# A decoder layer on eight cores: ScalarE's weight passes twice as wide, and seven steps of the loop at other places

## The chip, the cores and the metric

The kernel runs on the 8 cores of one Trainium2 chip, one program on every core, with no exchange between the cores. The time is that of the slowest core, in microseconds (us) of the device. A core has five engines that run their own instruction streams in order: TensorE (PE, its weight loads PEld), VectorE (DVE), ScalarE (ACT), GpSimd (POOL) and SyncE (SP, which here only issues transfers). An instruction that waits holds back all that is queued behind it on its engine.

## The reference

One post-norm decoder layer on x of 4 x 256 x 256 and a context of 4 x 256 x 128, in float32:

```python
x = layernorm(x + mamba(x))       # 512 channels, 16 states, conv of 4 taps, gate, output product
x = layernorm(x + x_m)            # x_m = x @ softmax((ctx Wq + bq)(ctx Wk + bk)^T)^T
x = layernorm(x + bitlinear(silu(bitlinear(x, W1)), W2))   # 256 -> 1024 -> 256
```

The state recursion of `mamba` is `h = dA_t * h + dBu_t`, `y = sum over n of h * C_t`, with `dA = exp(-exp(A_log) * dt)` and `dBu = dt * B * hs`. `bitlinear` rounds each row of its input to 255 levels by the row's largest magnitude, and its weight to -1, 0, 1 by the mean magnitude m of the whole weight: `wq = clip(round(w / m), -1, 1) * m`.

## The kernel before

Each core computes 128 rows of the output and, for the recursion, also the 128 tokens ahead of them (`T` = 256 columns). The 512 channels lie in 4 chunks of 128 partitions; the 16 states are taken in pairs, so the recursion is 32 **steps**: step s is chunk s // 8 and states 2 (s % 8) and the one after. One loop over `SLOTS` (0 to 35) is written out on every engine, and each engine runs through it at its own pace, held by semaphores.

In a step, ScalarE makes the two decays of a pair (`decays`, L734, two exponentials of 255 columns). TensorE makes the input terms of a step in one of four PSUM banks (`input_terms`, L463, four matmul rows a step) for the states but the last pair of a chunk; for that pair (steps 7, 15, 23, 31) GpSimd makes them in SBUF (`ub`, L883) from a broadcast row `Bb` that a transfer brings. VectorE runs the recursion over 2 x 256 columns in one instruction (`scan_states`, L1050), GpSimd multiplies the new states by C (`apply_c`, `hc`, L895), and TensorE adds them over the states (`sum_y`, L483, four steps behind). The rings between them: ScalarE may be 12 steps ahead of the scans, TensorE's input terms 4, the states are kept for 8.

Between those instructions, at slots that four tables name (`PE_AT`, `ACT_AT`, `POOL_AT`, `DVE_AT`), the engines do the rest of the layer. At slot s an engine first does its part of the recursion (VectorE that of step s - 1), then what the tables put there. What matters here:

- **u**: `dt_times_hs` of chunks 2 and 3 on VectorE (L1012), transposed by TensorE (`u_transpose(2)`, L411) and copied by ScalarE (`read_uT(2)`, L676) for the input terms from step 16 on. TensorE's `skip_term(1)` at slot 12 uses the same bank as `u_transpose(2)` and waits for that copy.
- **q and k**: TensorE's `query_key` (L379), then two additions of a bias by VectorE (`read_qk`, L999 and L1000), TensorE's `energy` (L387), VectorE's maximum of a row (`energy_max`, L1021), ScalarE's `exp_energy` (L686, slot 17) and VectorE's `inverse_sum` (L1026, slot 17, ahead of scan 17), which waits for the exponentials.
- **Weights**: of each weight (2,048 columns in SBUF), the magnitudes are summed, of w1 by VectorE (`abs_w1`, four pieces of 512), of w2 by ScalarE (`abs_w2`, L703, four pieces of 512). TensorE sums over the partitions (`sum_weights`, L444), VectorE takes the mean and its reciprocal (`weight_mean`, L1032 and L1034), and ScalarE makes the levels in two passes over each piece, `scale_weights` (L712) and `sign_weights` (L721). The first `scale_weights` of a weight waits for that weight's reciprocal. All of w1's and the scaling of w2 are in the loop, the four sign passes of w2 behind it, after a table load and ahead of `read_q` (L744).
- **w1's constant**: `step_of_w1` on GpSimd (L907, `wback`), one column, behind the last `apply_c`; it is read when the feed-forward part scales its rows.

Bank 7 of PSUM is used in turn by `qk`, `wsum1`, `wsum2` and others; a use starts when the one ahead of it in the list has been read.

Of the kernel before, what the change touches and what calls it, by code (L numbers as in the profile page):

```python
# [23 lines left out]
P = 128  # L24
CORES = 8
B, L, H = 4, 256, 256
# [6 lines left out]
STEPS = DC * PAIRS  # L33
# [16 lines left out]
V_BQ = V_BDT + DC  # L50
V_BK, V_PREFIX, V_ALL = V_BQ + 1, V_BQ + 2, V_BQ + 3
BC_ROWS = 2 * N

ACT = mybir.ActivationFunctionType
AX = mybir.AxisListType
# [9 lines left out]
    ["dt1", "uT2", "y1", "y3"],  # L65
    ["bc", "y0", "y2", "acc0"],
    ["dt0", "gate", "energy", "vT", "acc1"],
    ["dt2", "uT1", "qk", "wsum1", "wsum2", "zT0", "attT", "zT1", "zT2", "wg", "zT3", "qT", "down"],
]
BANK = {name: bank for bank, names in enumerate(BANK_USES) for name in names}  # L70
TURN = {name: turn for names in BANK_USES for turn, name in enumerate(names)}
# [9 lines left out]
LAG_Y = 4  # L81
SLOTS = range(0, STEPS + LAG_Y)

PE_AT = {"vG": STEPS + 1, "v": STEPS + 2, "gate": 3, "uT": {3: 1, 10: 2}, "qk": 8, "wsum1": 11, "energy": 12, "zT": {18: 0, 25: 1, 28: 2},
         "wsum2": 15, "add_z": {21: 0, 27: 1, 30: 2}, "attT": 22, "wg": 31}
ACT_AT = {"gate": 5, "uT": {4: 1, 11: 2}, "zT": {19: 0, 26: 1, 29: 2}, "ex": 17, "attT": 24,
          "w2_abs": {9: 0, 10: 1, 12: 2, 13: 3}, "scale": ({15: 0, 16: 1, 18: 2, 20: 3}, {24: 0, 25: 1, 27: 2, 28: 3}),
          "sign": ({17: 0, 19: 1, 21: 2, 22: 3}, {})}
POOL_AT = {"ssum": 18}
DVE_AT = {"u": {7: 2, 8: 3}, "w1_abs": {1: 3}, "g2": 6, "qk": 9, "w1_mean": 12, "energy": 13, "z": {12: 0, 20: 1, 27: 2},  # L90
          "ssum": 17, "w2_mean": 16, "vT": STEPS - 1}
POOL_LEAD = 3
LOW_PAIRS = 1
HIGH_PAIRS = 7
PIECES = 4

WARM_UP = 8
WAIT_FILL = (2, 2)
# [3 lines left out]
def decoder_layer(nc, xT_d, win_d, vec_d, ident_d, wx_d, wing_d, wbc_d, wdt_d, ctxT_d, wqk_d, wnat_d, woutT_d,  # L102
                  w1_d, w2_d, c_d, b_d, out_d):
    with ExitStack() as ctx:
        def sb(name, shape, dt=F32):
            return ctx.enter_context(nc.sbuf_tensor(name, shape, dt))
# [7 lines left out]
        vec = sb("vec", [P, V_ALL])  # L114
# [12 lines left out]
        vT = sb("vT", [P, HK, M])  # L127
        w1f = sb("w1f", [P, HK * F])
        w2f = sb("w2f", [P, FK * H])
        w1q = sb("w1q", [P, HK, F], BF16)  # L130
        w2q = sb("w2q", [P, FK, H], BF16)
# [22 lines left out]
        u = sb("u", [P, DC, T])  # L154
        uT = sb("uT", [P, DC, 2, P])

        gth = sb("gth", [P, DI])
        g2 = sb("g2", [P, DI])
        qk = sb("qk", [P, 2, H])
        ex = sb("ex", [P, HK, H])  # L160
        nmax = sb("nmax", [P, HK])
        ssum = sb("ssum", [P, HK])
# [5 lines left out]
        h = sb("h", [P, H_RING, 2, T])  # L168
        hc = sb("hc", [P, HC_RING, 2, M])
        z = sb("z", [P, DC, P])  # L170
        zT = sb("zT", [P, DC, M])

        wsum = sb("wsum", [P, 2 * PIECES])
        wmean = sb("wmean", [P, 2])
        winv = sb("winv", [P, 2])

# [15 lines left out]
        qT = sb("qT", [P, HK, M], BF16)  # L192
# [34 lines left out]
        h_ready, hc_ready, y_summed = sem("h_ready"), sem("hc_ready"), sem("y_summed")  # L227
        wabs_ready, winv_ready = [sem("w1_abs_ready"), sem("w2_abs_ready")], sem("winv_ready")
# [13 lines left out]
        def read(name):  # L242
            return bank_read[BANK[name]]

        def bank(name):
            return banks[BANK[name]][:, :]

        def wait_full(eng, name):
            eng.wait_ge(full(name), TURN[name] + 1)
# [13 lines left out]

            wait_read(eng, f"dt{min(c, 2)}")

        def piece(tile, i):
            size = tile.shape[1] // PIECES
            return slice(i * size, (i + 1) * size)

        def inputs(step):  # L270
# [44 lines left out]
        def _(pe):  # L315
# [119 lines left out]

            def sum_weights(i):

                name, lo, hi = f"wsum{i + 1}", i * PIECES, (i + 1) * PIECES
                pe.wait_ge(wabs_ready[i], PIECES)
                wait_free(pe, name)  # L440
                if i == 0:
                    pe.wait_ge(tiles_ready, 1)
                for at in range(lo, hi):
                    mm = nc.tensor.matmul(bank(name)[:, 0:1], mean_of[:, :], wsum[:, at:at + 1], start=(at == lo),  # L444
                                          stop=(at == hi - 1))
                mm.then_inc(full(name), 1)
# [182 lines left out]
        def _(act):  # L629
# [64 lines left out]
            def read_wg():  # L694
                wait_full(act, "wg")
                nc.scalar.copy(wout2[:, 1, :], bank("wg")[:, 0:H]).then_inc(read("wg"), 1)

            def abs_w2(i):

                if i == 0:  # L700
                    act.wait_ge(ld["w2"], 16)
                at = PIECES + i
                nc.scalar.activation(w2q[:, :, :].rearrange("p k h -> p (k h)")[:, piece(w2f, i)], w2f[:, piece(w2f, i)],  # L703
                                     ACT.Abs, accum_out=wsum[:, at:at + 1]).then_inc(wabs_ready[1], 1)

            def scale_weights(which, i):
# [7 lines left out]
            def sign_weights(which, i):  # L714

                tile, out, done = ((w1f, w1q[:, :, :].rearrange("p k f -> p (k f)"), w1q_ready),
                                   (w2f, w2q[:, :, :].rearrange("p k h -> p (k h)"), w2q_ready))[which]
                if which == 0 and i == 0:
                    act.wait_ge(tiles_ready, 1)
                act.wait_ge(wscaled_ready[which], i + 1)  # L720
                nc.scalar.activation(out[:, piece(tile, i)], tile[:, piece(tile, i)], ACT.Sign,  # L721
                                     bias=nround[:, 0:1]).then_inc(done, 1)
# [15 lines left out]
            def read_z(c):  # L738
                wait_full(act, f"zT{c}")
                nc.scalar.mul(zT[:, c, :], bank(f"zT{c}")[:, 0:P], 0.5).then_inc(read(f"zT{c}"), 1)  # L740
# [47 lines left out]
            for s in SLOTS:  # L788
                if s < STEPS:
                    decays(s)  # L790
                if s in ACT_AT["uT"]:
                    read_uT(ACT_AT["uT"][s])
                if s == ACT_AT["ex"]:
                    exp_energy()
                if s == ACT_AT["gate"]:
                    gate_tanh()
                if s == ACT_AT["attT"]:
                    read_att()
                if s in ACT_AT["w2_abs"]:
                    abs_w2(ACT_AT["w2_abs"][s])  # L800
                for which in range(2):
                    if s in ACT_AT["scale"][which]:
                        scale_weights(which, ACT_AT["scale"][which][s])
                    if s in ACT_AT["sign"][which]:
                        sign_weights(which, ACT_AT["sign"][which][s])
                if s in ACT_AT["zT"]:
                    read_z(ACT_AT["zT"][s])
            read_wg()
            read_z(DC - 1)
            nc.scalar.preload_act_table_set("silu_and_others")  # L810
            for i in range(PIECES):
                sign_weights(1, i)
            read_q()
# [8 lines left out]
        def _(pool):  # L822
# [80 lines left out]

            def step_of_w1():

                pool.wait_ge(winv_ready, 1)
                link(nc.gpsimd.tensor_scalar(wback[:, :], wmean[:, 0:1], EPS / 127.0, 1.0, ALU.mult, ALU.mult))  # L907

# [31 lines left out]
        def _(dve):  # L940
# [53 lines left out]
                    a = nc.vector.tensor_scalar(diag_B[:, half, n, :], ident[:, :], bc[:, half, n:n + 1], None, ALU.mult)  # L994
                a.then_inc(diag_low_ready, 1)

            def read_qk():
                wait_full(dve, "qk")
                nc.vector.tensor_scalar(qk[:, 0, :], bank("qk")[:, 0:H], vec[:, V_BQ:V_BQ + 1], None, ALU.add)  # L999
                nc.vector.tensor_scalar(qk[:, 1, :], bank("qk")[:, H:2 * H], vec[:, V_BK:V_BK + 1], None,  # L1000
                                        ALU.add).then_inc(read("qk"), 1)

            def abs_w1(i):
                if i == 0:
                    dve.wait_ge(ld["w1"], 16)
                nc.vector.tensor_reduce(wsum[:, i:i + 1], w1f[:, piece(w1f, i)], AX.X, ALU.add,
                                        apply_absolute_value=True).then_inc(wabs_ready[0], 1)

            def dt_times_hs(c):
# [137 lines left out]
            first_B_diagonals(1)  # L1147
            dt_times_hs(1)
            read_uT0()
            for i in range(PIECES - 1):  # L1150
                abs_w1(i)
            for s in SLOTS:
                if 0 <= s - 1 < STEPS:
                    scan_states(s - 1)
                if s == STEPS:
                    last_apply_c()
                if s == DVE_AT["energy"]:
                    energy_max()
                if s == DVE_AT["g2"]:
                    gate_silu()  # L1160
                if s == DVE_AT["ssum"]:
                    inverse_sum()
                if s == DVE_AT["w1_mean"]:
                    weight_mean(0)
                if s == DVE_AT["w2_mean"]:
                    weight_mean(1)
                if s in DVE_AT["u"]:
                    dt_times_hs(DVE_AT["u"][s])
                if s == DVE_AT["qk"]:
                    read_qk()  # L1170
                if s in DVE_AT["w1_abs"]:
                    abs_w1(DVE_AT["w1_abs"][s])
                if s == DVE_AT["vT"]:
                    read_vT()
                if s in DVE_AT["z"]:
                    apply_gate(DVE_AT["z"][s])
# [53 lines left out]
```

## Time and profile before

| | us |
|---|---|
| three runs: median (lowest, highest) | 83.11 (81.77, 90.37) |
| the profiled execution | 82.95 |
| its span on the slowest core, core 3 | 81.2 |
| spans of the other cores | 78.3 to 80.6 |
| core 3, busy: PE, DVE, ACT, POOL | 70.2, 61.7, 59.2, 45.0 |
| core 3, first scan starts, last scan ends | 20.50, 63.55 |

A profile is of one execution on core 3. Times in it are us from the span's start. A row of the timeline merges neighbours of one kind: start, length to the end of the last one, engine, line, operation, output <- inputs, shapes, count, and in brackets the engine's idle time ahead of it. The lengths overlap, since the next instruction starts before the one ahead has ended: what one costs its engine is the distance to the next start.

### The profile page before, as it was taken

Reading aid. Unit: us, or ns where it says so; the run is one execution under the profiler, and the core shown is the slowest. Engines: PE = TensorE matmul, PEld = TensorE weight load, DVE = VectorE, ACT = ScalarE, POOL = GpSimd, SP = SyncE. Lnnn points to the kernel's source line nnn. Section 1 sums busy time; section 2 is a strip of 40 time slices with the busy share of each in tenths; the row PEclk is TensorE's granted clock in tenths of the full one; section 3 lists DMA queues with packets and bytes.
Section 4 is the critical chain, followed back from the end, with each engine's and each line's share of the span. In section 5 each row is a group of like instructions: output and inputs, shape, how many; then the busy total and the mean of one; then the engine's idle time right before and its main releaser. Section 6 shows DMA issues by size and latency. Waiting matters only on the chain.

```text
span 81.2 us, 1231 instructions; the slowest of 8 cores (78.3 to 81.2 us)
## 1 busy us (share of the span) xinstructions
PE 70.2 (86%) x387; PEld 55.6 (69%) x387; DVE 61.7 (76%) x101; ACT 59.2 (73%) x128; POOL 45.0 (56%) x69
## 2 busy tenths in 40 slices
PE   4999499979998949999999999999999779698700
PEld 4977299858766828899898899988897454243400
DVE  1003584597899999999999999999999629649370
ACT  4247646579999909699999999999992089363630
POOL 3010896049958799646949589996698304000000
PEclk9999999999999999999999999999999999999999
DMA  1767999300999992000000000000000000000001
GB/s 5 237 179 143 297 304 326 145 9 0 88 290 274 379 384 85 0 4 0 0 0 4 8 0 0 0 0 0 0 0 0 0 8 0 0 0 0 0 0 65
DMA packets 3210, 6.56 MB, mean 81 GB/s; under 512 B 498, under 2 KB 1924, under 8 KB 2948
## 3 DMA queue, kind: packets, MB, share of 16 engines
q1 hardware_dynamic: 3060, 6.35, 27.0%
q10 hardware_dynamic: 144, 0.13, 0.5%
q8 instruction: 3, 0.05, 0.2%
q14 instruction: 3, 0.02, 0.1%
HBM read 6.34 MB, written 0.14 MB: 80 GB/s over the span
## 4 chain that ended last, share of the span: by engine, by line
ACT 33%; DMA 21%; PE 17%; DVE 15%; issue 5%; SPq 4%; POOL 2%; DVEq 0%; ACTq 0%
ACT decay L734 17%; DMA Bb<-b_rows 11%; DMA win<-in_win 8%; DVE h L1050 4%; ACT w2f L712 3%; ACT w1q L721 3%; SPq L279 3%; ACT w1f L712 2%; PE bank L351 2%; PE bank L463 2%; PE bank L361 2%; DMA c_rows<-bc_rows 2%; PE bank L483 2%; DVE hmax L1101 2%; POOL ub L883 2%
## 5 line engine op out<-in xcount | busy, mean ns | idle before, releaser
L1050 DVE TENSOR_TENSOR_SCAN h<-decay,bank 128x512 f32<-128x512 f32 x28 | 32.5, 1202 | 0.9 <-PE bank L463 0.7
L895 POOL TENSOR_TENSOR hc<-h,Cb 128x256 f32<-128x256 f32 x31 | 25.2, 826 | 7.8 <-DVE h L1050 6.6
L463 PE MATMUL bank<-diag_B,uT 128*128 128x256 f32 x112 | 28.6, 382 | 0.5 <-DVE uT L1016 0.5
L734 ACT ACTIVATE decay<-dt,negA 128x255 f32<-128x255 f32 x64 | 27.8, 501 | 0.0
L463 PEld LDWEIGHTS bank<-diag_B,uT 128*128 128x128 f32 x112 | 19.5, 190 | 2.5 <-DVE uT L1016 0.8
L483 PE MATMUL bank<-ident,hc 128*128 128x128 f32 x64 | 12.1, 277 | 1.7 <-POOL hc L895 1.5
L483 PEld LDWEIGHTS bank<-ident,hc 128*128 128x128 f32 x64 | 8.3, 141 | 4.8 <-POOL hc L895 2.3
L869 POOL TENSOR_TENSOR diag_B<-ident,bc 128x512 f32<-128x512 f32 x6 | 6.2, 1056 | 3.8 <-DVE diag_B L994 3.8
L492 PE MATMUL bank<-w1q,identb 128*128 128x512 bf16 x27 | 6.2, 379 | 0.0
L1050 DVE TENSOR_TENSOR_SCAN h<-decay,ub 128x512 f32<-128x512 f32 x4 | 5.9, 1482 | 0.0
L333 PE MATMUL bank<-xT,win 128*128 128x256 f32 x16 | 4.8, 450 | 1.2 <-DMA win<-in_win 1.1
L883 POOL TENSOR_TENSOR ub<-u,Bb 128x512 f32<-128x512 f32 x4 | 5.1, 1274 | 0.6 <-DMA Bb<-b_rows 0.6
L957 DVE SCALAR_TENSOR_TENSOR conv<-bank,vec,conv 128x255 f32<-128x255 f32 (+2 forms) x9 | 4.3, 481 | 1.3 <-ACT conv L641 0.9
L333 PEld LDWEIGHTS bank<-xT,win 128*128 128x128 f32 x16 | 3.3, 226 | 2.6 <-DMA win<-in_win 1.8
L320 PE MATMUL bank<-ones 128*128 128x128 f32 x16 | 3.8, 431 | 1.2 <-DVE ones L949 1.2
L492 PEld LDWEIGHTS bank<-w1q,identb 128*128 128x128 bf16 x27 | 2.6, 98 | 3.1
L320 PEld LDWEIGHTS bank<-ones 128*128 128x128 f32 x16 | 3.5, 330 | 1.2 <-DVE ones L949 1.2
L703 ACT ACTIVATE w2q<-w2f 128x512 bf16<-128x512 f32 x4 | 2.5, 620 | 1.9 <-DMA w2f<-in_w 1.9
L740 ACT ACTIVATE zT<-bank 128x128 f32<-128x128 f32 x4 | 1.1, 272 | 3.3 <-PE bank L512 3.3
L951 DVE TENSOR_SCALAR negA<-negA 128x64 f32<-128x64 f32 x1 | 0.2, 196 | 4.3 <-ACT negA L772 4.3
L911 POOL TENSOR_TENSOR std<-vareps,phalf 128x1 f32<-128x1 f32 x1 | 0.6, 568 | 4.5 <-DVE vareps L1082 4.5
L712 ACT ACTIVATE w2f<-w2f,winv 128x512 f32<-128x512 f32 x4 | 2.9, 729 | 0.0
(136 smaller groups left out, 110.7 us busy)
## 6 DMA issues: line engine op xcount, KB each, us to landing
w1f<-in_w SPq DMA_DIRECT2D x1, 1024.0 KB, 10.0
w2f<-in_w SPq DMA_DIRECT2D x1, 1024.0 KB, 11.1
Cb<-c_rows SPq DMA_DIRECT2D x1, 768.0 KB, 7.6
wing<-in_wing SPq DMA_DIRECT2D x1, 512.0 KB, 10.8
win<-in_win SPq DMA_DIRECT2D x3, 128.0 KB, 5.0
woutT<-in_woutT SPq DMA_DIRECT2D x1, 384.0 KB, 9.9
xT<-in_xT SPq DMA_DIRECT2D x1, 256.0 KB, 4.0
wx<-in_wx SPq DMA_DIRECT2D x1, 256.0 KB, 7.0
```

What stands on the lines that cost most here:

```text
L320: nc.tensor.matmul(bank("bc")[:, 0:P], ones[:, 0:P], ones[:, 0:P], start=True, stop=True)
L333: mm = nc.tensor.matmul(bank(name)[:, 0:T], win[:, c, k, :], xT[:, k, :], start=(k == 0), stop=(k == HK - 1))
L463: mm = nc.tensor.matmul(inputs(step).rearrange("p (j t) -> p j t", j=2)[:, :, half * M:(half + 1) * M], uT[:, c, half, :], diag_B[:, half, ...
L483: mm = nc.tensor.matmul(bank(f"y{c}")[:, 0:P], hc[:, step % HC_RING, j, :], ident[:, :], is_transpose=True, start=False, stop=(n + j == N ...
L492: nc.tensor.matmul(bank("q2T1"), identb[:, :], w1q[:, 0, 0:512], start=True, stop=True)
L712: nc.scalar.activation(w, w, ACT.Copy, scale=winv[:, which:which + 1], bias=ROUND).then_inc(wscaled_ready[which], 1)
L734: a = nc.scalar.activation(decay[:, step % DECAY_RING, j, 1:T], dt[:, c, 1:T], ACT.Exp, scale=negA[:, i:i + 1])
L869: nc.gpsimd.tensor_tensor(diag_B[:, :, n, :], ident[:, :].unsqueeze(1).unsqueeze(1).to_broadcast([P, 2, 2, P]), bc[:, :, n].unsqueeze(3).t ...
L883: nc.gpsimd.tensor_tensor(ub[:, turn % 2, :, :], u[:, c, :].unsqueeze(1).to_broadcast([P, 2, T]), Bb[:, POOL_PAIRS.index(n // 2), :, :], A ...
L895: nc.gpsimd.tensor_tensor(hc[:, step % HC_RING, :, :], h[:, step % H_RING, :, M:T], Cb[:, n:n + 2, :], ALU.mult).then_inc(hc_ready, 1)
L957: return nc.vector.scalar_tensor_tensor(out=conv[:, c, j:T], in0=bank(f"proj{c}")[:, 0:T - j], scalar=vec[:, V_CONV + c * K + K - 1 - j:V_ ...
L1050: nc.vector.tensor_tensor_scan(h[:, step % H_RING, :, :].rearrange("p j t -> p (j t)"), decay[:, step % DECAY_RING, :, :].rearrange("p j t ...
```

## The change

The pieces of ScalarE's passes become 1,024 columns wide (`PIECES` 2): two instead of four `abs_w2`, two instead of four `scale_weights` and `sign_weights` for each weight. The second scaling pass of w2 moves behind the loop, after the table load there. The sum of w1's magnitudes stays in four pieces on VectorE. The bias of q and k is added by ScalarE (`read_qk` at its slot 12), no longer by VectorE (slot 9). `sum_weights(0)` moves from slot 11 to 6, `weight_mean(0)` from 12 to 7, and w1's first scaling pass from slot 15 to 8. u of chunks 2 and 3 moves from slots 7 and 8 to 4 and 5, `u_transpose(2)` from 10 to 8, `query_key` from 8 to 9, `energy` from 12 to 13, `energy_max` from 13 to 14. w1's constant on GpSimd waits for the last scan.

```diff
-    [..., "dt2", "uT1", "qk", "wsum1", "wsum2", ...],
+    [..., "dt2", "uT1", "wsum1", "qk", "wsum2", ...],
...
-PE_AT = {"vG": STEPS + 1, "v": STEPS + 2, "gate": 3, "uT": {3: 1, 10: 2}, "qk": 8, "wsum1": 11, "energy": 12, "zT": {18: 0, 25: 1, 28: 2},
-         "wsum2": 15, "add_z": {21: 0, 27: 1, 30: 2}, "attT": 22, "wg": 31}
-ACT_AT = {"gate": 5, "uT": {4: 1, 11: 2}, "zT": {19: 0, 26: 1, 29: 2}, "ex": 17, "attT": 24,
-          "w2_abs": {9: 0, 10: 1, 12: 2, 13: 3}, "scale": ({15: 0, 16: 1, 18: 2, 20: 3}, {24: 0, 25: 1, 27: 2, 28: 3}),
-          "sign": ({17: 0, 19: 1, 21: 2, 22: 3}, {})}
+PE_AT = {"gate": 3, "uT": {3: 1, 8: 2}, "wsum1": 6, "qk": 9, "energy": 13, "wsum2": 15, "zT": {18: 0, 25: 1, 28: 2},
+         "add_z": {21: 0, 27: 1, 30: 2}, "attT": 22, "wg": 31, "vG": STEPS + 1, "v": STEPS + 2}
+ACT_AT = {"uT": {4: 1, 11: 2}, "gate": 5, "qk": 12, "ex": 17, "zT": {20: 0, 27: 1, 29: 2}, "attT": 24,
+          "w2_abs": {10: 0, 12: 1}, "scale": ({8: 0, 9: 1}, {22: 0}), "sign": {14: 0, 16: 1}}
 POOL_AT = {"ssum": 18}
-DVE_AT = {"u": {7: 2, 8: 3}, "w1_abs": {1: 3}, "g2": 6, "qk": 9, "w1_mean": 12, "energy": 13, "z": {12: 0, 20: 1, 27: 2},
-          "ssum": 17, "w2_mean": 16, "vT": STEPS - 1}
+DVE_AT = {"w1_abs": {1: 3}, "u": {4: 2, 5: 3}, "g2": 6, "w1_mean": 7, "energy": 14, "z": {12: 0, 20: 1, 27: 2},
+          "w2_mean": 16, "ssum": 17, "vT": STEPS - 1}
...
-PIECES = 4
+ABS_PIECES = (4, 2)
+PIECES = 2
...
+            def read_qk():
+                wait_full(act, "qk")
+                nc.scalar.activation(qk[:, 0, :], bank("qk")[:, 0:H], ACT.Identity, bias=vec[:, V_BQ:V_BQ + 1])
+                nc.scalar.activation(qk[:, 1, :], bank("qk")[:, H:2 * H], ACT.Identity,
+                                     bias=vec[:, V_BK:V_BK + 1]).then_inc(read("qk"), 1)
...
+                if s in ACT_AT["sign"]:
+                    sign_weights(0, ACT_AT["sign"][s])
                 if s in ACT_AT["zT"]:
                     read_z(ACT_AT["zT"][s])
+                if s == ACT_AT["qk"]:
+                    read_qk()
             read_wg()
             read_z(DC - 1)
             nc.scalar.preload_act_table_set("silu_and_others")
+            scale_weights(1, 1)
             for i in range(PIECES):
                 sign_weights(1, i)
             read_q()
...
             def step_of_w1():
 
+                pool.wait_ge(h_ready, STEPS)
                 pool.wait_ge(winv_ready, 1)
...
-            def read_qk():
-                wait_full(dve, "qk")
-                nc.vector.tensor_scalar(qk[:, 0, :], bank("qk")[:, 0:H], vec[:, V_BQ:V_BQ + 1], None, ALU.add)
-                nc.vector.tensor_scalar(qk[:, 1, :], bank("qk")[:, H:2 * H], vec[:, V_BK:V_BK + 1], None,
-                                        ALU.add).then_inc(read("qk"), 1)
```

## Rows read from the trace of the kernel before

**Rows 1.** Groups by line and shape, VectorE, 20.4 to 64 us.

```profile
L1050 DVE TENSOR_TENSOR_SCAN h<-decay,bank 128x512 f32<-128x512 f32 x28 | 32.5, 1202 | 0.9 <-PE bank L463 0.7
```

**Rows 2.** Windows: length, busy PE, PEld, DVE, ACT, POOL, clock, DMA.

```profile
46.00:52.00 6.00, 6.00 (x42) 5.53 (x41) 6.00 (x7) 6.00 (x15) 5.19 (x8) 1.00 0.00 0
```

**Rows 3.** Timeline of VectorE, 22 to 46 us.

```profile
22.21 5.66 DVE L1050 TENSOR_TENSOR_SCAN h<-decay,bank 128x512 f32<-128x512 f32 x5
27.78 0.66 DVE L981 SCALAR_TENSOR_TENSOR g<-gth,bank 128x512 f32<-128x512 f32 x1
28.36 1.21 DVE L1050 TENSOR_TENSOR_SCAN h<-decay,bank 128x512 f32<-128x512 f32 x1
29.49 0.82 DVE L1012 TENSOR_TENSOR u<-dt,hs 128x256 f32<-128x256 f32 x1
30.24 1.74 DVE L1050 TENSOR_TENSOR_SCAN h<-decay,ub 128x512 f32<-128x512 f32 x1
...
33.84 0.45 DVE L999 TENSOR_SCALAR qk<-bank,vec 128x256 f32<-128x256 f32 x1
...
34.61 3.43 DVE L1050 TENSOR_TENSOR_SCAN h<-decay,bank 128x512 f32<-128x512 f32 x3
37.96 0.13 DVE L1032 TENSOR_SCALAR wmean<-bank 128x1 f32<-128x1 f32 x1
...
45.09 0.14 DVE L1026 RECIPROCAL srec<-ssum 128x2 f32<-128x2 f32 x1
45.15 3.42 DVE L1050 TENSOR_TENSOR_SCAN h<-decay,bank 128x512 f32<-128x512 f32 x3
```

**Rows 4.** Timeline of ScalarE, 25 to 43 us.

```profile
25.30 3.29 ACT L734 ACTIVATE decay<-dt,negA 128x255 f32<-128x255 f32 x8
30.49 0.63 ACT L703 ACTIVATE w2q<-w2f 128x512 bf16<-128x512 f32 x1 [1.91 <-DMA w2f<-in_w]
...
34.04 0.59 ACT L676 COPY uT<-bank 128x512 f32<-128x512 f32 x1 [0.62 <-PE bank L411]
34.52 0.91 ACT L734 ACTIVATE decay<-dt,negA 128x255 f32<-128x255 f32 x2
...
38.94 0.71 ACT L712 ACTIVATE w1f<-w1f,winv 128x512 f32<-128x512 f32 x1
39.55 0.90 ACT L734 ACTIVATE decay<-dt,negA 128x255 f32<-128x255 f32 x2
...
41.76 0.46 ACT L686 ACTIVATE ex<-bank,nmax 128x256 f32<-128x256 f32 x1
...
42.66 0.72 ACT L721 ACTIVATE w1q<-w1f,nround 128x512 bf16<-128x512 f32 x1
```

**Rows 5.** Timeline of TensorE, 30 to 60 us.

```profile
30.09 0.44 PE L483 MATMUL bank<-ident,hc 128*128 128x128 f32 x2 [1.22 <-POOL hc L895]
...
37.12 1.03 PE L387 MATMUL bank<-qk 128*128 128x256 f32 x4
...
58.74 1.03 PE L463 MATMUL bank<-diag_B,uT 128*128 128x256 f32 x4
```

**Rows 6.** Timeline of GpSimd, 26 to 64 us.

```profile
26.10 1.42 POOL L895 TENSOR_TENSOR hc<-h,Cb 128x256 f32<-128x256 f32 x2 [0.40 <-DMA Cb<-c_rows]
...
61.75 0.72 POOL L895 TENSOR_TENSOR hc<-h,Cb 128x256 f32<-128x256 f32 x1 [0.24 <-DVE h L1050]
62.56 0.98 POOL L907 TENSOR_SCALAR wback<-wmean 128x1 f32<-128x1 f32 x1
```

**Rows 7.** Timeline of VectorE, the loop's end.

```profile
56.88 4.79 DVE L1050 TENSOR_TENSOR_SCAN h<-decay,bank 128x512 f32<-128x512 f32 x4
...
61.90 1.65 DVE L1050 TENSOR_TENSOR_SCAN h<-decay,ub 128x512 f32<-128x512 f32 x1
```

**Rows 8.** Timeline of ScalarE, behind the loop.

```profile
66.84 2.56 ACT L721 ACTIVATE w2q<-w2f,nround 128x512 bf16<-128x512 f32 x4
```

**Rows 9.** The chain that ended last: start, length, what.

```profile
70.30 0.38 ACT qT L744
```

More of the change, by code:

```diff
@@ L67 @@
     ["dt0", "gate", "energy", "vT", "acc1"],
-    ["dt2", "uT1", "qk", "wsum1", "wsum2", "zT0", "attT", "zT1", "zT2", "wg", "zT3", "qT", "down"],
+    ["dt2", "uT1", "wsum1", "qk", "wsum2", "zT0", "attT", "zT1", "zT2", "wg", "zT3", "qT", "down"],
 ]
@@ L171, in decoder_layer @@
         zT = sb("zT", [P, DC, M])
-        wsum = sb("wsum", [P, 2 * PIECES])
+        wsum = sb("wsum", [P, sum(ABS_PIECES)])
         wmean = sb("wmean", [P, 2])
@@ L264, in wait_dt, with piece @@
             wait_read(eng, f"dt{min(c, 2)}")
-        def piece(tile, i):
-            size = tile.shape[1] // PIECES
+        def piece(tile, i, pieces=PIECES):
+            size = tile.shape[1] // pieces
             return slice(i * size, (i + 1) * size)
@@ L436, in sum_weights @@
             def sum_weights(i):
-                name, lo, hi = f"wsum{i + 1}", i * PIECES, (i + 1) * PIECES
-                pe.wait_ge(wabs_ready[i], PIECES)
+                name, lo = f"wsum{i + 1}", i * ABS_PIECES[0]
+                hi = lo + ABS_PIECES[i]
+                pe.wait_ge(wabs_ready[i], ABS_PIECES[i])
                 wait_free(pe, name)
@@ L701, in abs_w2 @@
                     act.wait_ge(ld["w2"], 16)
-                at = PIECES + i
-                nc.scalar.activation(w2q[:, :, :].rearrange("p k h -> p (k h)")[:, piece(w2f, i)], w2f[:, piece(w2f, i)],
+                at = ABS_PIECES[0] + i
+                part = piece(w2f, i, ABS_PIECES[1])
+                nc.scalar.activation(w2q[:, :, :].rearrange("p k h -> p (k h)")[:, part], w2f[:, part],
                                      ACT.Abs, accum_out=wsum[:, at:at + 1]).then_inc(wabs_ready[1], 1)
@@ L803, in _ @@
                         scale_weights(which, ACT_AT["scale"][which][s])
-                    if s in ACT_AT["sign"][which]:
-                        sign_weights(which, ACT_AT["sign"][which][s])
+                if s in ACT_AT["sign"]:
+                    sign_weights(0, ACT_AT["sign"][s])
                 if s in ACT_AT["zT"]:
                     read_z(ACT_AT["zT"][s])
+                if s == ACT_AT["qk"]:
+                    read_qk()
             read_wg()
@@ L1005, in abs_w1 @@
                     dve.wait_ge(ld["w1"], 16)
-                nc.vector.tensor_reduce(wsum[:, i:i + 1], w1f[:, piece(w1f, i)], AX.X, ALU.add,
+                nc.vector.tensor_reduce(wsum[:, i:i + 1], w1f[:, piece(w1f, i, ABS_PIECES[0])], AX.X, ALU.add,
                                         apply_absolute_value=True).then_inc(wabs_ready[0], 1)
@@ L1149, in _ @@
             read_uT0()
-            for i in range(PIECES - 1):
+            for i in range(ABS_PIECES[0] - 1):
                 abs_w1(i)
@@ L1168, in _ @@
                     dt_times_hs(DVE_AT["u"][s])
-                if s == DVE_AT["qk"]:
-                    read_qk()
                 if s in DVE_AT["w1_abs"]:
```

## The prediction

> **What bounds the kernel now.** I read the groups of VectorE first. Of 28 scans with terms from TensorE the group shows 0.9 us of idle time ahead of them in all, and 0.7 of that is the wait before the first one [rows 1]: from 20.50 to 63.55 VectorE hardly ever waits. The window of 46 to 52 us then shows that it isn't alone: TensorE, VectorE and ScalarE are each busy for 6.00 of 6.00 us, at the full clock [rows 2]. So the loop is held by VectorE, and two engines have little to spare; which of them gets late first must come from laying the instructions of each end to end, with what each waits for. The timelines give the prices. A scan costs VectorE 1.11 us (five from 22.21 to 27.78) [rows 3]. A step's two decays cost ScalarE 0.80 (eight decays in 3.29, two in 0.90: three pairs in 2.39) [rows 4]. A scan that reads `ub`, with both operands in SBUF, can take longer: 1.74 and 1.65 us [rows 3, 7].
>
> **VectorE loses work.** The two bias additions go: from 33.84 to 34.61, 0.77 us [rows 3]. The means, the maximum and the piece sums only change place. u of chunk 2 cost 0.75 (29.49 to 30.24) with GpSimd at work beside it [rows 3, 6]; I take chunk 3 for the same, 1.50 in all. An addition of 256 columns costs 0.385 (half of 0.77), the lower bound for a u. At their new places, behind scans 3 and 4, about 25.55 and 27.0, GpSimd pauses for 0.40 just before 26.10 and is then busy to 27.52 [rows 6]: I take 0.38 and 0.75, 1.13 for the two, and keep 0.77 to 1.50. If nothing else waited, scan 17 would start at 45.15 - 0.77 - 0.37 = 44.0.
>
> **ScalarE's passes.** A pass of 512 columns costs 0.61 (38.94 to 39.55), a decay of 255 columns 0.40 [rows 4]. That is 0.83 ns a column and 0.19 fixed, and so 1.04 for 1,024 columns, against 1.22 for two halves; 1.22 is the upper bound, 1.00 the lower. The passes of `abs_w2` I take for the same. q and k on ScalarE are two instructions of 256 columns from PSUM with a bias. The copy of 512 columns out of PSUM cost 0.48 (34.04 to 34.52), the two exponentials with bias and the reading of a sum 0.90 (41.76 to 42.66) [rows 4]: between these ends I take 0.70, nearer to the exponentials, which also carry a bias.
>
> **The new wait, and it decides.** ScalarE's first pass over w1 now stands at its slot 8, and waits for the reciprocal that VectorE makes at its slot 7. ScalarE runs some steps ahead: pair 6 starts at 25.30, so pair 8 is done at 25.30 + 3 x 0.80 = 27.70 [rows 4]. VectorE begins the mean only behind scan 6. Scan 6 started at 28.36, and the two u now stand ahead of it: 28.36 + 1.13 = 29.49, plus the scan 1.11, plus the mean and reciprocal (0.13 and 0.14 with the gap between them, 0.31) gives 30.91 [rows 3]. ScalarE starts the pass at 30.95 (bounds 30.6 to 31.3). It stood idle before too, 1.91 for w2's load until 30.49 and 0.62 for u [rows 4]; now it is 3.25 in one piece, and pair 9, which was ready by 28.6, is queued behind the wait and the pass. From 30.95 on it has, up to the end of the exponentials at slot 17:
>
> six passes (two scalings, two magnitudes, two signs) 6.24; pairs 9 to 17, 9 x 0.797 = 7.17; the copy of u 0.48; q and k 0.70; exponentials 0.90. Sum 15.49, so 46.44.
>
> Before, the same point was reached at 42.66 [rows 4], since w1's passes were spread to slot 22. VectorE's `inverse_sum` waits for just these exponentials ahead of scan 17: 45.09 before, 46.5 after. Scan 17 starts at 46.55 in place of 45.15 [rows 3], so 1.4 us late, although VectorE's own work is 1.1 us shorter; it waits some 2.5 us in all, first for pairs 10 to 13, at the last for the exponentials. Behind scan 17 the rest of the loop is VectorE's as before. ScalarE has 14 pairs, one pass and a copy left, 11.2 + 1.04 + 0.48 and three small ones, and is done about 59.7; pair 18 is there at 47.24, scan 18 wants it at 47.66, and from then on ScalarE gains 0.3 a step. The idle time that was left in the group of scans, 0.2 [rows 1], goes. Net 1.4 - 0.2 = +1.2 at the loop's end.
>
> **TensorE.** `sum_weights(0)` at slot 6 lies ahead of the 1.22 us in which TensorE waited for GpSimd until 30.09 [rows 5], and costs nothing there. w2's sum has half the products, which is off the path. Energy can only start when ScalarE has read q and k, 30.95 + 4.16 + 3.19 + 0.48 + 0.70 = 39.5, against 37.12 [rows 5]; but input 13 now stands ahead of it, and of the 2.4 about 1.3 stay, and 0.9 after the shorter sum of w2. TensorE had input 30 ready at 59.77 (58.74 + 1.03) for a scan that started at 60.47 (56.88 + 4.79 - 1.20) [rows 5, 7]: 0.7 in hand, and VectorE comes 1.2 later, so it stays covered.
>
> **Behind the loop.** Three passes of 1.04 take the place of four: 66.84 + 3.12 = 69.96, ahead of the copy of qT at 70.30 [rows 8, 9]. Cost 0, with 0.34 to spare; at 1.22 a pass it would cost 0.2.
>
> **w1's constant.** It looks as if `wback`, 0.98 long from 62.56, held up the last scan, 1.65 long from 61.90, where others take 1.20 [rows 1, 6, 7]. But the `hc` of step 30 ran from 61.75 to 62.47; 62.47 + 1.11 = 63.58 is the scan's end within 0.03, and `wback` ends at 63.54, with the scan. The scan waited for `hc`, and `wback` for the scan. So moving it gains 0; behind the last scan it can meet VectorE's last product with C (0 to 0.98, I take 0, as that is queued directly behind the scan on the same engine and GpSimd must first be told). What follows on GpSimd behind the new wait is wanted only after the second norm. The Trainium skill, "SBUF — State Buffer", section "Who interferes with whom", says that a VectorE instruction with two inputs in SBUF and a GpSimd instruction that reads SBUF exclude each other, and the later one blocks fully. By that the trace reads as above and this part gives nothing; were both merely slowed, it would give 0.45 and the sum would be 83.7.
>
> **The sum.** Profiled execution 82.95 (81.2 of span) + 1.2 = 84.15; I say 84.2. The median of the runs shown lies 0.16 above the profiled execution, the lowest 1.2 below it. 2% (1.66 us) is about what a measurement of this kernel can tell from no change.
>
> **Rivals.**
> *ScalarE keeps up* and VectorE's saving stands: 82.95 - 0.77 - 0.37 - 0.2 = 81.6. For it: VectorE is the engine without gaps, and ScalarE's passes in the loop come to 7 x 1.04 = 7.3 us in place of 16 x 0.61 = 9.8. It needs the exponentials done by 44.0, that is passes of (44.0 - 30.95 - 9.25) / 6 = 0.63, or the reciprocal 2.4 earlier; the rows show neither. Chance 0.14. The Trainium skill, "Perfetto Trace Analysis", section "Optimizing Scalar/DVE Operations", speaks for this rival: with VectorE saturated, moving work to ScalarE and grouping it can help. The same section says, against the change, that an engine which isn't saturated but causes bubbles on others is better served by smaller instructions; the order of ScalarE's queue above is such a case.
> *Slower by more: a wide pass saves nothing* over two narrow ones. 1.22 each: 6 x 0.18 = 1.08 before scan 17, and 0.2 behind the loop: 85.4. It passes 2% from 1.12 a pass on. Against it: decays and passes lie on one line per column. Chance 0.15.
> *TensorE takes over*: its inputs have 0.7 + 1.2 - 0.9 = 1.0 in hand at the end; if ScalarE reads q and k over 1.0 later than above (the copy of u ahead of them could wait for TensorE, as it did for 0.62 [rows 4]), the input terms come late; at 1.7 later, 84.9. Chance 0.06.
>
> **How the numbers follow.** My forecast has 0.65, with its own range from 83.4 (u at 0.77, passes of 1.00, q and k at 0.48) to 85.0. The range given, 82.0 to 85.6, leaves out most of the first rival and little of the second. Faster by over 2%, below 81.3: only the first rival's lower part, 0.05. Slower by over 2%, above 84.6: most of the second and third and the forecast's upper end, 0.25. Within: 0.70.
>
> **What would show it.** ScalarE idle for about 3.2 us ahead of the first w1 pass, released by VectorE's reciprocal; passes of 1.04; scans 10 to 13 with idle time released by ScalarE's decays; `inverse_sum` waiting for the exponentials; scan 17 near 46.5; no such wait behind it; the last scan as long as before; ScalarE idle ahead of the copy of qT. I'm wrong if VectorE has no idle time between scans 8 and 17, or if the wide passes take much less or more than 1.04.

## The result, and the profile after

The changed kernel takes 83.88 us (median of 4 runs, 83.83 to 84.05), the kernel before 82.81 beside it: a ratio of 1.0172, 95% interval 1.0132 to 1.0212. The ratio, here and in the table below, compares the fast runs alone (of the four runs before one was slow, at 90.37), so it isn't the quotient of the two medians. The forecast was 84.2, between 82.0 and 85.6, slower by 1.5%. The profiled execution now has a span of 82.1 us, on core 2.

The group of the scans on VectorE, after; it answers to [rows 1] (busy and mean | idle time ahead of them, and who ended it):

```profile
L1056 DVE TENSOR_TENSOR_SCAN h<-decay,bank 128x512 f32<-128x512 f32 x28 | 32.7, 1202 | 2.7 <-ACT decay L742 1.9 <-PE bank L464 0.7
```

The scans cost what they cost before. New are 1.9 us of waiting for ScalarE's decays. The windows, after, beside [rows 2]:

```profile
34.00:42.00 8.00, 5.13 (x31) 4.07 (x29) 6.04 (x8) 8.00 (x19) 4.78 (x7) 1.00 0.00 1
46.00:52.00 6.00, 6.00 (x43) 5.39 (x42) 5.72 (x7) 6.00 (x16) 4.45 (x7) 1.00 0.00 0
```

From 34 to 42 us ScalarE alone is busy throughout, and VectorE stands still for 2 of 8 us. Between 46 and 52 the picture of before is back. The timeline of VectorE, after, shows where (idle time ahead in brackets); it answers to [rows 3, 7]:

```profile
24.51 0.86 DVE L1018 TENSOR_TENSOR u<-dt,hs 128x256 f32<-128x256 f32 x1
25.30 1.21 DVE L1056 TENSOR_TENSOR_SCAN h<-decay,bank 128x512 f32<-128x512 f32 x1
26.43 1.08 DVE L1018 TENSOR_TENSOR u<-dt,hs 128x256 f32<-128x256 f32 x1
27.43 1.21 DVE L1056 TENSOR_TENSOR_SCAN h<-decay,bank 128x512 f32<-128x512 f32 x1
...
30.43 0.16 DVE L1040 RECIPROCAL winv<-wmean 128x1 f32<-128x1 f32 x1
...
36.34 1.22 DVE L1056 TENSOR_TENSOR_SCAN h<-decay,bank 128x512 f32<-128x512 f32 x1 [0.62 <-ACT decay L742]
...
40.17 1.22 DVE L1056 TENSOR_TENSOR_SCAN h<-decay,bank 128x512 f32<-128x512 f32 x1 [1.31 <-ACT decay L742]
...
46.28 0.17 DVE L1032 RECIPROCAL srec<-ssum 128x2 f32<-128x2 f32 x1 [0.57 <-ACT ex L687]
46.39 3.44 DVE L1056 TENSOR_TENSOR_SCAN h<-decay,bank 128x512 f32<-128x512 f32 x3
...
62.82 1.65 DVE L1056 TENSOR_TENSOR_SCAN h<-decay,ub 128x512 f32<-128x512 f32 x1
```

Scans 11 and 13 wait for their decays, `inverse_sum` for the exponentials: 0.62 + 1.31 + 0.57 = 2.50 us, and scan 17 starts at 46.39. Behind it VectorE runs without a gap again. The timeline of ScalarE, after, beside [rows 4, 8, 9], gives the reason:

```profile
30.63 1.15 ACT L720 ACTIVATE w1f<-w1f,winv 128x1024 f32<-128x1024 f32 x1 [3.89 <-DVE winv L1040]
31.69 0.89 ACT L742 ACTIVATE decay<-dt,negA 128x255 f32<-128x255 f32 x2
32.48 1.13 ACT L720 ACTIVATE w1f<-w1f,winv 128x1024 f32<-128x1024 f32 x1
33.52 0.89 ACT L742 ACTIVATE decay<-dt,negA 128x255 f32<-128x255 f32 x2
...
38.47 0.46 ACT L701 ACTIVATE qk<-bank,vec 128x256 f32<-128x256 f32 x1
38.82 0.46 ACT L702 ACTIVATE qk<-bank,vec 128x256 f32<-128x256 f32 x1
39.18 1.70 ACT L742 ACTIVATE decay<-dt,negA 128x255 f32<-128x255 f32 x4
...
46.15 2.50 ACT L742 ACTIVATE decay<-dt,negA 128x255 f32<-128x255 f32 x6
...
68.82 2.17 ACT L729 ACTIVATE w2q<-w2f,nround 128x1024 bf16<-128x1024 f32 x2
71.22 0.37 ACT L752 COPY qT<-bank 128x256 bf16<-128x256 bf16 x1 [0.23 <-PE bank L540]
```

ScalarE, some four steps ahead of VectorE, reaches its slot 8 and waits 3.89 us for a reciprocal that VectorE makes only behind scan 6. From 30.63 to 46.15, 15.52 us, it then never pauses, and it is late the whole way.

The slowest core isn't the same in the two profiles, so I also took each core's loop, from the start of the first scan to the end of the last, out of its trace. Before, the eight loops took 41.8 to 43.05 us, median 42.4; after, 43.9 to 45.0, median 44.2. On the median core the change costs 1.8 us. The spans lay between 78.3 and 81.2 before and lie between 81.4 and 82.1 after, and the time is that of the slowest core. Before, that was core 3, with the longest loop and also the latest first scan, at 20.50 (18.93 to 20.17 on the others). After, it is core 2, with the longest loop and the earliest first scan, at 19.45 (19.61 to 20.16 on the others). So the longest span grew by 0.9 only.

### The profile page after: what moved, and what is told of

The parts are those of the page before. It is cut to its first block, busy times and chain, and to the rows that moved or that the text cites. A ratio compares the mean times of both kernels' runs of the same rounds, so it can differ in the third digit from the quotient of the medians.

```text
span 82.1 us, 1211 instructions; the slowest of 8 cores (81.4 to 82.1 us)
## 1 busy us (share of the span) xinstructions
PE 69.3 (84%) x382; PEld 54.6 (67%) x383; DVE 61.2 (75%) x99; ACT 58.1 (71%) x118; POOL 43.7 (53%) x69
## 4 chain that ended last, share of the span: by engine, by line
ACT 33%; DVE 28%; PE 17%; issue 10%; DMA 7%; SPq 3%; DVEq 0%; ACTq 0%
ACT decay L742 18%; DVE h L1056 12%; DMA win<-in_win 7%; ACT w1f L720 3%; ACT w2q L711 3%; ACT w1q L729 3%; SPq L279 3%; PE bank L464 2%; PE bank L351 2%; PE bank L398 2%; DVE u L1018 2%; PE bank L361 2%; DVE hmax L1107 2%; PE bank L333 1%; PE bank L565 1%
## 5 line engine op out<-in xcount | busy, mean ns | idle before, releaser
L906 POOL TENSOR_TENSOR hc<-h,Cb 128x256 f32<-128x256 f32 x31 | 24.4, 797 | 11.2 <-DVE h L1056 10.6
L742 ACT ACTIVATE decay<-dt,negA 128x255 f32<-128x255 f32 x64 | 27.2, 501 | 0.0
L720 ACT ACTIVATE w1f<-w1f,winv 128x1024 f32<-128x1024 f32 x2 | 2.3, 1141 | 3.9 <-DVE winv L1040 3.9
L333 PE MATMUL bank<-xT,win 128*128 128x256 f32 x16 | 4.1, 404 | 0.9 <-DMA win<-in_win 0.9
L474 PE MATMUL bank<-diag_D,hs 128*128 128x128 f32 x8 | 1.6, 287 | 2.1 <-ACT uT L677 2.1
L474 PEld LDWEIGHTS bank<-diag_D,hs 128*128 128x128 f32 x8 | 1.4, 189 | 2.6 <-ACT uT L677 2.5
```

The costliest lines, as they stand in the source:

```text
L333: mm = nc.tensor.matmul(bank(name)[:, 0:T], win[:, c, k, :], xT[:, k, :], start=(k == 0), stop=(k == HK - 1))
L720: nc.scalar.activation(w, w, ACT.Copy, scale=winv[:, which:which + 1], bias=ROUND).then_inc(wscaled_ready[which], 1)
L742: a = nc.scalar.activation(decay[:, step % DECAY_RING, j, 1:T], dt[:, c, 1:T], ACT.Exp, scale=negA[:, i:i + 1])
L906: nc.gpsimd.tensor_tensor(hc[:, step % HC_RING, :, :], h[:, step % H_RING, :, M:T], Cb[:, n:n + 2, :], ALU.mult).then_inc(hc_ready, 1)
```

## The experiments

All were compared with the kernel before on the same chip; "loop" is the length just described, on the median core of the profiled execution.

| kernel | median us | ratio to before, interval | loop, us |
|---|---|---|---|
| before | 82.81 to 83.16 | 1 | 42.4 |
| changed | 83.88 | 1.0172 (1.0132 to 1.0212) | 44.2 |
| narrow | 85.16 | 1.0258 (1.0155 to 1.0362) | 45.1 |
| const_early | 84.03 | 1.0165 (1.0092 to 1.0238) | 44.1 |
| late_signs | 83.78 | 1.0081 (1.0040 to 1.0122) | 43.6 |
| qk_vector | 83.61 | 1.0064 (1.0022 to 1.0107) | 43.6 |
| qk_only | 83.45 | 1.0029 (0.9978 to 1.0080) | 42.7 |
| late_qk_vector | 81.75 | 0.9874 (0.9811 to 0.9936) | 42.1 |
| early_mean_u_old | 82.20 | 0.9855 (0.9732 to 0.9978) | 41.5 |
| early_mean | 81.04 | 0.9814 (0.9747 to 0.9880) | 41.0 |
| late_passes | 81.62 | 0.9805 (0.9725 to 0.9885) | 41.6 |
| early_late | 81.56 | 0.9785 (0.9717 to 0.9852) | 40.9 |

**Take the queue apart: late passes.**

```diff
-"scale": ({8: 0, 9: 1}, {22: 0}), "sign": {14: 0, 16: 1}}
+"scale": ({15: 0, 18: 1}, {26: 0}), "sign": {20: 0, 22: 1}}
```

> The changed kernel with w1's two scaling passes at slots 15 and 18, its sign passes at 20 and 22, and w2's first scaling pass at 26; all else as changed. Theory (ScalarE's queue: the wait at slot 8 and six wide passes ahead of the exponentials make the decays late): VectorE waits nowhere in the loop but for the first scan, ScalarE waits for w2's load at slot 10 instead; the saved 0.77 of VectorE, and up to 0.6 more, then stand: about 81.4 us, 1.4 below the kernel before and 2.5 below the changed one. Rival (the wide passes, or q and k on ScalarE, or the earlier u are slow in themselves): stays near 83.9.

81.62 us, ratio 0.9805. VectorE's group of scans in this kernel, and ScalarE's wait for w2's load, which takes the place of the wait for the reciprocal:

```profile
L1056 DVE TENSOR_TENSOR_SCAN h<-decay,bank 128x512 f32<-128x512 f32 x28 | 32.5, 1201 | 1.0 <-PE bank L464 0.9
```

```profile
31.16 1.06 ACT L711 ACTIVATE w2q<-w2f 128x1024 bf16<-128x1024 f32 x1 [2.28 <-DMA w2f<-in_w]
```

No wait for decays is left in this group. Small waits that the expectation didn't have are there: 0.19 for the decays ahead of the scan of step 23, which reads `ub` and is in the other group, and 0.07 and 0.19 for TensorE's input terms ahead of scans 28 and 29. The wide passes, q and k on ScalarE, the earlier u and the later constant are all still there, so none of them is what makes the changed kernel slow. This edit moves the passes and takes away the wait together; the next two part them.

**The load without the wait: early mean.**

```diff
-"wsum1": 6,
+"wsum1": 4,
-"w1_mean": 7,
+"w1_mean": 5,
```

> The changed kernel with the sum of w1 at TensorE's slot 4 and its mean at VectorE's slot 5, two slots earlier each; ScalarE's passes stay at slots 8, 9, 14 and 16. Theory (the wait at slot 8 costs ScalarE 2.7 to 3.9 us, more than VectorE's waits of 2.5 us in all): the reciprocal is there at about 27.5, ScalarE goes on with hardly a pause at slot 8, and with the same passes ahead of the exponentials VectorE waits at most 0.4 us: 81.6 us, as with the late passes. Rival (the passes ahead of the exponentials are too many, whenever they start): 83 us, with the waits for pairs 11 and 13 still there.

81.04 us, ratio 0.9814. The passes stand where the change put them. The reciprocal on VectorE, then ScalarE's end of pair 8, its first pass, and its arrival behind the exponentials; last the group of scans:

```profile
27.13 0.17 DVE L1040 RECIPROCAL winv<-wmean 128x1 f32<-128x1 f32 x1
```

```profile
25.10 2.49 ACT L742 ACTIVATE decay<-dt,negA 128x255 f32<-128x255 f32 x6
27.49 1.14 ACT L720 ACTIVATE w1f<-w1f,winv 128x1024 f32<-128x1024 f32 x1
...
42.99 2.49 ACT L742 ACTIVATE decay<-dt,negA 128x255 f32<-128x255 f32 x6
```

```profile
L1056 DVE TENSOR_TENSOR_SCAN h<-decay,bank 128x512 f32<-128x512 f32 x28 | 32.4, 1198 | 0.8 <-PE bank L464 0.7
```

The reciprocal is ready at 27.30, ScalarE comes by at 27.49 and doesn't pause. The same load takes 42.99 - 27.49 = 15.50 us, as in the changed kernel, and ends 3.16 us earlier. So the wait at slot 8 is what made the change slow, and the rival (too many passes, whenever they start: 83 us) falls. The six passes do little harm when they begin on time, but ScalarE is then only just on time: on six of the other cores, though not on the slowest, `inverse_sum` waits 0.09 to 0.52 us for the exponentials. The longest of these waits, on core 3:

```profile
42.84 0.17 DVE L1032 RECIPROCAL srec<-ssum 128x2 f32<-128x2 f32 x1 [0.52 <-ACT ex L687]
```

**The wait without part of the load: late signs.**

```diff
-"scale": ({8: 0, 9: 1}, {22: 0}), "sign": {14: 0, 16: 1}}
+"scale": ({8: 0, 9: 1}, {26: 0}), "sign": {20: 0, 22: 1}}
```

> The changed kernel with only the sign passes of w1 moved behind the exponentials (slots 20 and 22) and w2's scaling pass to 26; the wait at slot 8 stays. Theory: the exponentials come 2.1 us earlier and VectorE no longer waits for them, but the waits for pairs 11 and 13 stay (1.9 us), since they come from the late start and from four passes, the copy of u and q, k: 83.2 us. Rival (the front-loaded passes ahead of the exponentials are the whole loss): 82.0, below the kernel before.

83.78 us, ratio 1.0081. The loop is 0.6 shorter than the changed kernel's, which is the 0.57 that `inverse_sum` had waited. The waits of scans 11 and 13, 0.61 and 1.30, stay:

```profile
L1056 DVE TENSOR_TENSOR_SCAN h<-decay,bank 128x512 f32<-128x512 f32 x28 | 32.6, 1201 | 2.7 <-issue 1.3 <-PE bank L464 0.7 <-ACT decay L742 0.6
```

(For the 1.3 the profile names no releaser; it is the wait ahead of scan 13, as in the changed kernel.) The waits came as expected; the time missed the expected 83.2 by 0.6. Thinning the load behind the wait gives back a fifth of what removing the wait gives (0.63 of 3.16 us of loop).

**The width of the passes: narrow.**

```diff
-ABS_PIECES = (4, 2)
-PIECES = 2
+ABS_PIECES = (4, 4)
+PIECES = 4
```

and each slot makes both halves, one behind the other.

> The changed kernel with every pass of 1,024 columns as two of 512 one behind the other, in the same slot. Theory: each pair of halves costs 0.18 more, six of them ahead of the exponentials 1.1 us, and 0.2 behind the loop where three of them stand: 85.2 us. Rival (the width is no matter, or the wide passes do harm by being long): 83.9 or less.

85.16 us. ScalarE's first pass and the end of the part behind the loop, where the copy of qT now follows the signs with no idle time:

```profile
30.42 1.34 ACT L720 ACTIVATE w1f<-w1f,winv 128x512 f32<-128x512 f32 x2 [2.87 <-DVE winv L1044]
31.66 0.89 ACT L742 ACTIVATE decay<-dt,negA 128x255 f32<-128x255 f32 x2
...
69.90 2.54 ACT L729 ACTIVATE w2q<-w2f,nround 128x512 bf16<-128x512 f32 x4
72.35 0.35 ACT L752 COPY qT<-bank 128x256 bf16<-128x256 bf16 x1
```

Two halves cost 1.24 (30.42 to 31.66) against 1.06 for the whole (30.63 to 31.69): 0.18, as the rows of decays and passes had said. VectorE waits 4.0 us in the loop in place of 2.5. The wide pass itself is a gain; without it the change would have been slower by 2.6%.

**q and k, one edit in three places.** First in the changed kernel: the bias is added by VectorE again, at its slot 10.

```diff
-DVE_AT = {..., "g2": 6, "w1_mean": 7, ...
+DVE_AT = {..., "g2": 6, "qk": 10, "w1_mean": 7, ...
```

> The changed kernel with the bias of q and k on VectorE again (its slot 10), all else as changed. Theory (ScalarE sets the pace between scans 10 and 17, VectorE waits there for 2.5 us): 0.72 off ScalarE comes off the time and VectorE's 0.77 more is hidden in its waits: 83.2 us, less idle ahead of scan 13. Rival (VectorE sets the pace and the move saved its 0.77): 84.6.

83.61 us, ratio 1.0064; the loop 0.6 shorter. Putting work back on VectorE made the kernel faster. Of scan 13's wait 0.58 is left, and all of the 0.57 ahead of `inverse_sum`.

Second, the same edit on the late passes:

```diff
-DVE_AT = {..., "g2": 6, "w1_mean": 7, ...
+DVE_AT = {..., "g2": 6, "qk": 10, "w1_mean": 7, ...
-"scale": ({8: 0, 9: 1}, {22: 0}), "sign": {14: 0, 16: 1}}
+"scale": ({15: 0, 18: 1}, {26: 0}), "sign": {20: 0, 22: 1}}
```

> The late passes (slots 15, 18, 20, 22, 26) with the bias of q and k on VectorE again. Theory (with the late passes VectorE holds the loop): the same edit that took 0.9 us off the changed kernel now adds 0.7 to the late passes: 82.3 us, no wait of VectorE for decays. Rival (q and k on ScalarE cost time wherever the passes are): 81 us or less.

81.75 us, ratio 0.9874 against 0.9805; the loop 0.4 longer, and no wait for decays:

```profile
L1054 DVE TENSOR_TENSOR_SCAN h<-decay,bank 128x512 f32<-128x512 f32 x28 | 32.4, 1199 | 0.8 <-PE bank L464 0.7
```

Expected were 0.7 us more. By the loop and the ratio the sign turned, but the two intervals overlap, so the times don't show it. The traces show why it is less than 0.7: in the late passes scans 28 and 29 waited for TensorE's input terms, up to 0.46 and 0.19 us, on six of eight cores, and here on one core only. Part of what VectorE had been spared was lost in these waits.

Third, the reverse on the kernel before: only q and k move to ScalarE (`read_qk` at its slot 10).

```diff
-ACT_AT = {"gate": 5, "uT": ...
+ACT_AT = {"gate": 5, "qk": 10, "uT": ...
-DVE_AT = {..., "g2": 6, "qk": 9, "w1_mean": 12, ...
+DVE_AT = {..., "g2": 6, "w1_mean": 12, ...
```

> The kernel before with one part of the change: q and k biased by ScalarE (its slot 10) and no longer by VectorE. Theory (ScalarE and VectorE are level there, so what one loses the other gains): VectorE's 0.77 comes back as waits for ScalarE's decays between steps 20 and 30: 82.9 us, no change within 0.4. Rival (VectorE alone holds the loop of the kernel before): 82.1.

83.45 us, ratio 1.0029: no change that can be told. The groups of scans on VectorE, the second with operands of GpSimd:

```profile
L1052 DVE TENSOR_TENSOR_SCAN h<-decay,bank 128x512 f32<-128x512 f32 x28 | 32.5, 1203 | 1.3 <-PE bank L463 0.7 <-issue 0.3
L1052 DVE TENSOR_TENSOR_SCAN h<-decay,ub 128x512 f32<-128x512 f32 x4 | 6.3, 1574 | 0.2 <-ACT decay L740 0.2
```

Ahead of scans 12, 22, 23, 26 and 29 there are now 0.16, 0.13, 0.19, 0.17 and 0.13 us of idle time. The last was there before, so 0.65 of the 0.77 that VectorE was spared came back as waits. The last four are for ScalarE: those scans start 0.08 to 0.09 us behind the end of their decays. Scan 12's decays and input terms were there over 1 us earlier; what it waited for the profile doesn't name. The scan of step 23 now also starts 0.11 us behind a product of GpSimd and takes 1.70 us in place of 1.34. In the groups of the kernel before VectorE looks like the only bound; ScalarE has hardly more room.

**The constant: const_early.**

```diff
-                pool.wait_ge(h_ready, STEPS)
```

> The changed kernel without the wait of w1's constant for the last scan, so that it runs where it ran before. Theory (the last scan waits for the product with C of step 30, and the constant for the scan): no change against the changed kernel, 83.9 us, the last scan 1.65 long in both, the constant about 1 us long under it. Rival (the constant held the last scan): 84.3, the last scan longer than in the changed kernel.

84.03 us, ratio 1.0165 against 1.0172. The last scan in this kernel, and `wback` under it:

```profile
62.78 1.65 DVE L1055 TENSOR_TENSOR_SCAN h<-decay,ub 128x512 f32<-128x512 f32 x1
```

```profile
63.44 0.98 POOL L918 TENSOR_SCALAR wback<-wmean 128x1 f32<-128x1 f32 x1
```

The scan is 1.65 long with the constant under it and 1.65 without it. `wback`, issued under the scan, ends with it, at 64.42 and 64.43, as before.

**The place of u.** The early mean with u at VectorE's slots 7 and 8 and its transposes at TensorE's slot 10.

```diff
-PE_AT = {..., "uT": {3: 1, 8: 2}, "wsum1": 6, ...
+PE_AT = {..., "uT": {3: 1, 10: 2}, "wsum1": 4, ...
-DVE_AT = {..., "u": {4: 2, 5: 3}, "g2": 6, "w1_mean": 7, ...
+DVE_AT = {..., "u": {7: 2, 8: 3}, "g2": 6, "w1_mean": 5, ...
```

> The early mean with u of chunks 2 and 3 back at VectorE's slots 7 and 8 and its transposes at TensorE's slot 10, as in the kernel before. Theory (with ScalarE ahead, its copy of u at slot 11 is reached early and waits for the transposes): ScalarE waits about 0.9 at the copy, VectorE's u cost more beside GpSimd again, 82.1 us, 0.7 above the early mean. Rival (the place of u is no matter): 81.4.

82.20 us, ratio 0.9855, with an interval of 0.9732 to 0.9978 that holds both theories, so the times decide nothing. The trace has the expected wait, of another size on each core: ScalarE's copy of u waits for the transposes for 0.09 to 2.25 us on six cores, and on cores 3 and 5 not at all. On core 7, the slowest:

```profile
34.79 0.59 ACT L677 COPY uT<-bank 128x512 f32<-128x512 f32 x1 [2.25 <-PE bank L411]
```

The loops of this execution go with it: 41.04 and 41.08 us on the two cores without the wait, as in the early mean, then longer with each longer wait, by about its length, up to 43.39 on core 7. So in this execution the old place of u holds up the loop wherever ScalarE comes to the copy too early. It is one execution, of 82.54 us, where the four lay between 81.12 and 84.06; how long the wait is in the others, and so what the earlier u is worth in time, stays open.

**Both cures: early late.** The early mean (slots 4 and 5) and the late signs.

```diff
-"wsum1": 6,
+"wsum1": 4,
-"w1_mean": 7,
+"w1_mean": 5,
-"scale": ({8: 0, 9: 1}, {22: 0}), "sign": {14: 0, 16: 1}}
+"scale": ({8: 0, 9: 1}, {26: 0}), "sign": {20: 0, 22: 1}}
```

> The early mean (slots 4 and 5) with w1's scaling at 8 and 9, its sign passes at 20 and 22 and w2's scaling at 26. Theory: ScalarE is ahead all the way, no wait for it is left in the loop; what is left is VectorE's own work, with TensorE's input terms close behind at the loop's end: 81.5 us, no better than the late passes by more than 0.3. Rival (ScalarE is still the limit with the late passes): under 81.0.

81.56 us, ratio 0.9785: the lowest ratio of the versions, though it rests on two executions (80.76 and 81.11), and its interval overlaps those of the late passes and of the early mean. No wait for ScalarE is left. These two executions lie on both sides of the rival's 81.0, so theory and rival aren't told apart. All three versions beat the kernel before by about 2% (the intervals reach from 1.2 to 2.8%) and the changed one by some 3.5%.

## Why the prediction was right

It held in its bound and in its mechanism. The size came near in part by luck: two terms were mis-sized, and on the slowest core the larger error was made up by an earlier start of its loop.

- **The wait at slot 8.** Forecast: ScalarE starts w1's first pass at 30.95. Measured 30.63, released by VectorE's reciprocal. Early mean shows that this wait is the cause. The forecast had charged the front-loaded passes with it in one breath; alone, they cost next to nothing (a loop of 41.0 with them in the early mean, 40.9 with fewer in early late).
- **The load from there to the exponentials.** Forecast 15.49, measured 15.52. The passes cost 1.06 and 1.04 (forecast 1.04), q and k 0.71 (38.47 to 39.18; forecast 0.70).
- **VectorE's waits.** Forecast some 2.5 us ahead of scan 17, first for decays and at the last for the exponentials; measured 2.50. Scan 17 at 46.39 against 46.55. Only scans 11 and 13 wait on this core; scan 10 does on two others.
- **u: mis-sized.** Forecast 0.38 + 0.75 = 1.13, bounded at 0.77 and 1.50; measured 0.79 + 1.00 = 1.79 on core 2. My upper bound had only the products with C beside it. On this core `Bb` came earlier, and GpSimd was making step 7's terms at 25.95, which it began at 28.09 on core 3 before:

```profile
25.95 1.28 POOL L894 TENSOR_TENSOR ub<-u,Bb 128x512 f32<-128x512 f32 x1
```

  The second u, issued at 26.43, had to wait for that. On the other cores the two u cost between 0.64 and 1.31 together. That is why ScalarE stood idle for 3.89 on core 2 and for 2.74 to 3.40 on the others (forecast 3.25). The lower bound, 0.385 for a u, was off too: an undisturbed u took 0.32.
- **The rest of the loop: mis-sized.** From scan 17 to the end of the last scan it took 18.40 before (63.55 - 45.15) and 18.08 after (64.47 - 46.39); the forecast had given back 0.2 of that, not 0.32.
- **The baseline core, and the luck.** The sum was made against core 3, which had the longest loop (43.05, where the median core took 42.4) and the latest first scan. Against it, the loop's end came 0.92 later (64.47 against 63.55; forecast 1.2), though on the median core the loop grew by 1.8. The forecast amounts to a loop of 44.25 (20.50 to 64.75), and the eight loops lie around that, 43.86 to 45.02. But core 2's was 0.77 longer, 0.66 of it by u, and began 1.05 earlier. That these two nearly cancel is luck, and so is part of the agreement of 30.63 with 30.95 and of 46.39 with 46.55. The time is that of the slowest core; a forecast from one core alone can't tell a longer loop from a later start.
- **Behind the loop.** Three passes of 1.04 to 1.06 are covered: ScalarE is idle for 0.23 ahead of the copy of qT (forecast 0.34), and for none once the passes are narrow.
- **TensorE** waited, as its queue let expect, for the copy of u (2.1 us at `skip_term`) and for q and k (0.8 ahead of energy). The sum had no term for the first, and it cost the loop nothing: no scan but the first waited for input terms (0.7, as before).

```profile
PE bank L474 <- ACT uT L677: 2.1, 1, 2.1
PE bank L387 <- ACT qk L702: 0.8, 1, 0.8
```

- **The constant** gave nothing: const_early. The Trainium skill, "SBUF — State Buffer", section "Who interferes with whom", calls the port pair that VectorE and GpSimd share an exclusive lock; the trace agrees, with `wback` 0.98 long and ending with the scan when it is issued under it (const_early), and 0.42 long behind it in the changed kernel:

```profile
64.56 0.42 POOL L919 TENSOR_SCALAR wback<-wmean 128x1 f32<-128x1 f32 x1 [1.17 <-DVE h L1056]
```

- **The rivals.** "ScalarE keeps up" was a real version of the kernel and two slots away: priced at 81.6, and early mean runs at 81.04. "A wide pass saves nothing", priced at 85.4, is what the narrow kernel shows: 85.16. "TensorE takes over" didn't happen. The Trainium skill, "Perfetto Trace Analysis", section "Optimizing Scalar/DVE Operations", says that it may make sense to move work off a saturated VectorE; here that gave nothing by itself (qk_only), cost 0.6 of loop where ScalarE was late (qk_vector) and seems to have paid, by 0.4 of loop, where ScalarE was ahead (late_qk_vector). The prediction also held smaller instructions to suit a queue like ScalarE's here; the narrow kernel, with the same passes in halves, is slower.

## What to carry to other kernels

Where engines run one loop in order, each some steps ahead of the next, a wait's cost follows from the distance between the slots: an engine four steps ahead that waits at its slot 8 for something the other makes at slot 7 loses its whole lead, and all that is queued behind goes late with it. Ask of every moved step how far ahead the waiting engine is when it gets there, and move the producer forward (early mean) or the consumer back (late passes): here both took the wait away, and the times don't tell them apart. That an engine shows no idle time doesn't make it the only bound: take work off it and see which queue fills the gap.

## What the runs showed of the hardware that was not expected

- The cost of a VectorE product with two inputs in SBUF depends on what GpSimd happens to run at that moment: 0.32 us undisturbed, 1.00 beside the 1.28 us instruction of GpSimd in the changed kernel, and 1.43 where it was issued 0.06 us behind the start of that one (early_late, core 4).
- Before, the loop of a core goes with the time at which GpSimd makes step 7's terms, for which a transfer must have landed: 5.91 us after the first scan on the two cores with loops of 41.79, 7.56 and 7.59 on the two with 43.04 and 43.05, with the other four in order between them. That the one sets the other is read from these eight cores, not tested.
- In the early mean all eight loops lie between 41.03 and 41.22 us, where before they lay between 41.8 and 43.05. There ScalarE sets the pace up to scan 17: from its first decay to the exponentials it pauses nowhere for more than 0.15 us on any core, and scan 17 starts 0.14 to 0.17 us behind the end of the exponentials on all eight. The spread that VectorE gets from GpSimd is hidden behind that.
- The first scan with operands in SBUF took 1.11 to 1.12 there on every core, and 1.67 to 1.68 before. Before, it started 0.15 to 0.25 us behind a product of GpSimd; in the early mean it starts 0.15 to 0.17 ahead of it, and the product takes 1.56 in place of 0.73. So the one that is issued second pays. Early late has the same short scan on seven cores, and loops of 40.5 to 41.6: the short scan isn't what makes the loops equal.
